# Graph network: fix stages folded into their stages, two semaphore sets in turn, layer 1's rows by columns

**Trace summary.** One profiled execution on the slowest core, in us unless ns is written; L12 is line 12 of the kernel. 1 busy time (PEld: TensorE's weight loads), 2 busy tenths in 40 slices (PEclk: granted clock), 3 DMA queues, 4 the chain that ended last, 5 costly groups with the idle time before them and its releaser, 6 DMA issues. The chain is left out here.

```text
span 4643.4 us, 52239 instructions
## 1 busy us (share of the span) xinstructions
PE 3135.1 (68%) x13816; PEld 2068.1 (45%) x13816; DVE 3349.2 (72%) x7515; ACT 2070.0 (45%) x5449; POOL 2804.8 (60%) x2813
## 2 busy tenths in 40 slices
PE   7247776688882656637888588864767888466663
PEld 2035554466662444424545344443554444244431
DVE  9768887999983777747776376679975666765552
ACT  8147776677773777735666111102431111033331
POOL 0067775777725777657775677740007777257776
PEclk9679999899996666657777687776987777688886
DMA  4057776899974888859998566746976666387772
GB/s 149 24 169 255 251 258 216 249 299 299 295 240 160 298 297 297 281 196 341 353 347 334 165 199 203 208 139 229 374 294 188 205 195 208 92 305 248 242 242 74
DMA packets 609630, 1093.64 MB, mean 236 GB/s; under 512 B 144143, under 2 KB 348759, under 8 KB 608750
## 3 DMA queue, kind: packets, MB, share of 16 engines
q1 hardware_dynamic: 518422, 906.28, 57.9%
q0 software_dynamic: 90912, 184.01, 12.9%
HBM read 544.99 MB, written 583.13 MB: 243 GB/s over the span
## 5 line engine op out<-in xcount | busy, mean ns | idle before, releaser
L1800 PE MATMUL psB<-w,hsT 128*128 128x256 f32 x1568 | 570.6, 491 | 0.0
L2018 POOL DMA_INDIRECT out<-C,node_i x392 | 406.1, 1036 | 223.0 <-issue 114.2
L1775 ACT ACTIVATE hsT<-psA 128x512 f32<-128x512 f32 x224 | 114.8, 542 | 922.6 <-PE psA L1786 920.5
L1735 DVE TENSOR_TENSOR KV<-psB,E 128x512 f32<-128x512 f32 x448 | 277.7, 621 | 325.5 <-PE psB L1800 324.8
L912 POOL DMA_INDIRECT R<-t,src_i x392 | 389.5, 994 | 157.1 <-issue 121.1
L678 POOL DMA_INDIRECT R<-in_x,xidx_i x392 | 392.1, 1000 | 147.8 <-issue 119.3
L912 POOL DMA_INDIRECT R<-t,gl_i x392 | 397.0, 1013 | 122.8 <-issue 119.2
L1367 POOL DMA_INDIRECT R<-t,gl_i x392 | 395.1, 1008 | 123.0 <-issue 119.2
L1669 POOL DMA_INDIRECT H<-c,gl_i x392 | 389.1, 993 | 119.6 <-issue 118.6
L1669 POOL DMA_INDIRECT H<-hx,gl_i x392 | 385.9, 984 | 119.5 <-issue 119.5
L1800 PEld LDWEIGHTS psB<-w,hsT 128*128 128x128 f32 x1568 | 322.2, 231 | 147.9 <-issue 82.9
(11 more groups left out here) (413 smaller groups left out, 7701.3 us busy)
## 6 DMA issues: line engine op xcount, KB each, us to landing
sums<-R SPq DMA_DIRECT2D x224, 448.0 KB, 5.3
t<-O SPq DMA_DIRECT2D x112, 448.0 KB, 3.5
edge_emb<-E SPq DMA_DIRECT2D x112, 448.0 KB, 4.5
E<-edge_emb SPq DMA_DIRECT2D x112, 448.0 KB
vj<-KV SPq DMA_DIRECT2D x112, 448.0 KB
V<-vj SPq DMA_DIRECT2D x112, 448.0 KB, 6.8
t<-O SPq DMA_DIRECT2D x56, 462.0 KB
xe<-R SPq DMA_DIRECT2D x56, 448.0 KB, 4.1
```

Of the source, the lines that this page charges most:

```text
L1735: nc.vector.tensor_tensor(KV[:, v % VB, lo:lo + n, :, :], psB[:, b, 0:n * 2 * P].rearrange("p (j c d) -> p j c d", c=2, d=P), E[:, v % QB, ...
L1800: ins = nc.tensor.matmul(bank[:, j * 2 * P:(j + 1) * 2 * P], hsT[:, v % 2, (lo + j) * P:(lo + j + 1) * P], st.w4[:, conv, 0:2 * P], start= ...
L2018: nc.gpsimd.indirect_dma_start(out[:, :], bass.IndirectOffsetOnAxis(st.node_i[:, t:t + 1], 0), C[:, u % OB, j * P:(j + 1) * P], None, boun ...
```

**Timings so far.**

| what | us |
|---|---|
| median of 3 runs (4626.77 to 4637.3) | 4628.77 |
| profiled execution | 4645.16 |
| its span | 4643.4 |
| layer 1, first link of the sums to the last normalise | 804.5 to 1386.7 |
| fix stage of layer 1, first weight load to the next stage's first load | 1419.42 to 1434.40 |
| fix of layer 2, the same | 1995.01 to 2011.22 |
| fix of the residual stage, the same | 2568.67 to 2584.95 |
| fix of the first attention layer, the same | 3469.21 to 3481.22 |
| fix of the second, to the end of the span | 4631.40 to 4643.4 |

**Reference program.**

```python
def sage_gcn(h, W, b):
    agg = jax.ops.segment_sum(h[edge_src], edge_dst, num_segments=N)
    agg = (agg + h) * inv[:, None]
    return agg @ W + b
h = sage_gcn(feats, W0, b0)
h = jax.nn.relu(_layernorm(h, g0, be0))
h = sage_gcn(h, W1, b1)
h = jax.nn.relu(_layernorm(h, g1, be1))
h = sage_gcn(h, W2, b2)
...
h = transformer_conv(x, src, dst, edge_attr, Wq1, ...)
return transformer_conv(h, src, dst, edge_attr, Wq2, ...)
```

**Patch.** The five fix stages are no stages any more. Each becomes four functions, called at the end of the GpSimd, VectorE, ScalarE and TensorE programs of the stage before it, with semaphores and tiles of their own. GpSimd waits for the stores of the sums before it fetches the heads, and for the stores of the rows before it patches; TensorE waits for the tail. Two sets of 66 semaphores are used in turn: a stage clears the other's set, and the second barrier stands only in the first stage. In layer 1 the two wide operations become seven column operations that stand between the links of the sums; layer 2 keeps the old order (rows_behind).

```diff
 def fresh_semaphores(nc, st, names):
-    assert len(names) <= len(st.pool), len(names)
-    nc.gpsimd.sem_clear(range(st.pool[0].num, st.pool[-1].num + 1))
-    nc.all_engine_barrier()
-    return dict(zip(names, st.pool))
+
+    mine, others = st.pools[st.phase % 2], st.pools[1 - st.phase % 2]
+    assert len(names) <= len(mine), len(names)
+    nc.gpsimd.sem_clear(range(others[0].num, others[-1].num + 1))
+    if st.phase == 0:
+        nc.gpsimd.sem_clear(range(mine[0].num, mine[-1].num + 1))
+        nc.all_engine_barrier()
+    return dict(zip(names, mine))
...
+        fix = layer_fix(nc, st, s, sb, layer, self_e, out_t, [(sem, 16 * (NU // GB)) for sem in kept],
+                        [(sem, 16 * (NU // OB)) for sem in (sto if embed else sto + stx)])
         block = ctx.enter_context(nc.Block())
...
+            fix[0](pool)
...
+                if embed:
+                    rows_between(u)
+                else:
+                    rows_behind(u)
+
+            def scan(u, j):
+                t = u * J + j
+                if t > 0:
+                    before = R[:, u % GB, j - 1, 0:P] if j else R[:, (u - 1) % GB, J - 1, 0:P]
+                    row = R[:, u % GB, j, 0:P]
+                    own.mark(nc.vector.scalar_tensor_tensor(row, before, st.cont[:, t:t + 1], row, ALU.mult, ALU.add))
+
+            def rows_between(u):
+
+                summed = own.n
+                for j in range(J + 1):
+                    done = summed
+                    dve.wait_ge(s["step"], done)
+                    if j < J:
+                        scan(u, j)
+                        summed = own.n
+                    if j > 0:
+                        t = u * J + j - 1
+                        ins = nc.vector.scalar_tensor_tensor(X[:, u % NB, (j - 1) * P:j * P], R[:, u % GB, j - 1, 0:P],
+                                                             st.lastf[:, t:t + 1], L[:, u % LB, (j - 1) * P:j * P],
+                                                             ALU.mult, ALU.add)
+                        if j < J:
+                            own.mark(ins)
+                        else:
+                            ins.then_inc(s["xe"], 1)
+
+            def rows_behind(u):
                 for j in range(J):
-                    t = u * J + j
-                    if t > 0:
...
+                    own.wait()
+                    scan(u, j)
...
             nc.vector.tensor_copy(st.tail[:, :], R[:, (NU - 1) % GB, J - 1, 0:P]).then_inc(s["tail"], 1)
             dve.wait_ge(s["tail"], 1)
+            fix[1](dve)
...
+            fix[2](act)
...
+            fix[3](pe)
...
-def layer_fix_phase(nc, st, layer, self_e, out_t):
+def layer_fix(nc, st, s, sb, layer, self_e, out_t, sums_kept, rows_stored):
...
+    def gpsimd(pool):
+        for sem, n in sums_kept:
+            pool.wait_ge(sem, n)
+        nc.gpsimd.indirect_dma_start(head[:, :], None, st.sums[:, :],
+                                     bass.IndirectOffsetOnAxis(st.fix_self[:, 0:1], 0)).then_inc(got.sem, 16)
...
+        for sem, n in rows_stored:
+            pool.wait_ge(sem, n)
+        pool.wait_ge(f["o"], 1)
+        pool.sem_inc(f["fence"], 1)
...
-        st.pool = [semaphore(f"phase_sem{i}") for i in range(58)]
+        st.pools = [[semaphore(f"phase_sem{k}_{i}") for i in range(66)] for k in range(2)]
...
-        run(layer_fix_phase, 1, st.t0e, st.t1)
         run(sage_phase, 2, st.t1, st.t1, st.t2)
-        run(layer_fix_phase, 2, st.t1, st.t2)
         run(resid_phase)
-        run(resid_fix_phase)
```

More of the change, by code:

```diff
@@ L871, in sage_phase @@
              + [f"rs{k}" for k in range(GB)] + [f"{n}{k}" for n in ("ld", "st", "sx", "lv") for k in range(4)] + [f"{n}{k}" for n, c in (("ms", EB), ("es", XB)) for k in range(c)])
-    s = fresh_semaphores(nc, st, names)
+    s = fresh_semaphores(nc, st, names + [f"fix_{n}" for n in ["c", "fence", "step", "sd", "ve", "nm", "tp", "ht", "y", "o", "tx"]])
     ld, sto, stx, x_in = ([s[f"{n}{k}"] for k in range(4)] for n in ("ld", "st", "sx", "lv"))
@@ L994, in sums @@
                     dve.wait_ge(s["tp"], 2 * (u - NB) + 2)
-                for j in range(J):
-                    t = u * J + j
-                    if t > 0:
[L998 to L1002, removed]
+                if embed:
[26 more added lines that the diff above has]
+            def rows_behind(u):
+                for j in range(J):
+                    own.wait()
+                    scan(u, j)
                 own.wait()
@@ L1236, in _ @@
                     edge_transposes(k - 3)
-def layer_fix_phase(nc, st, layer, self_e, out_t):
+            fix[3](pe)
+def layer_fix(nc, st, s, sb, layer, self_e, out_t, sums_kept, rows_stored):
     aux_in = layer == 1
[L1242 to L1256, removed]
-                                         bass.IndirectOffsetOnAxis(st.fix_self[:, 0:1], 0)).then_inc(got.sem, 16)
[L1258 to L1275, removed]
-            st.put.n += 16
[L1277 to L1326, removed]
@@ new lines, in layer_fix @@
+    f = {n: s[f"fix_{n}"] for n in ["c", "fence", "step", "sd", "ve", "nm", "tp", "ht", "y", "o", "tx"]}
+    head = sb("fix_head", [P, P])
+    own_row = sb("fix_own_row", [P, P])
+    ends = sb("fix_ends", [P, W0COLS])
+    X, SQ, hT, O = (sb(f"fix_{n}", [P, P]) for n in ("X", "SQ", "hT", "O"))
+    x_row, O2 = sb("fix_x_row", [P, P]), sb("fix_O2", [P, P])
+    ve, sd, rs = sb("fix_ve", [P, 1]), sb("fix_sd", [P, 1]), sb("fix_rs", [P, 1])
+    got = st.got
+    def gpsimd(pool):
[3 more added lines that the diff above has]
+                                     bass.IndirectOffsetOnAxis(st.fix_self[:, 0:1], 0)).then_inc(got.sem, 16)
+        nc.gpsimd.indirect_dma_start(own_row[:, :], None, self_e[:, :],
+                                     bass.IndirectOffsetOnAxis(
+                                         st.fix_self[:, 0:1], 0)
+                                     ).then_inc(got.sem, 16)
+        got.n += 32
+        if aux_in:
+            nc.gpsimd.indirect_dma_start(ends[:, :], None, st.t0[:, :],
+                                         bass.IndirectOffsetOnAxis(st.end_node_i[:, 0:1], 0)
+                                         ).then_inc(got.sem, 16)
+            got.n += 16
+        else:
+            nc.gpsimd.indirect_dma_start(x_row[:, :], None, st.xe[:, :],
+                                         bass.IndirectOffsetOnAxis(st.fix_self[:, 0:1], 0)).then_inc(got.sem, 16)
+            got.n += 16
+        for sem, n in rows_stored:
+            pool.wait_ge(sem, n)
+        pool.wait_ge(f["o"], 1)
+        pool.sem_inc(f["fence"], 1)
+        nc.gpsimd.indirect_dma_start(out_t[:, :], bass.IndirectOffsetOnAxis(st.fix_e[:, 0:1], 0), O[:, :], None,
+                                     bounds_check=st.NR - 1, oob_is_err=False).then_inc(st.put.sem, 16)
+        st.put.n += 16
+        if not aux_in:
+            pool.wait_ge(f["tx"], 1)
+            pool.sem_inc(f["fence"], 1)
+            nc.gpsimd.indirect_dma_start(st.t2x[:, :], bass.IndirectOffsetOnAxis(st.fix_e[:, 0:1], 0), O2[:, :],
+                                         None, bounds_check=st.NR - 1, oob_is_err=False
+                                         ).then_inc(st.put.sem, 16)
+            st.put.n += 16
+        pool.wait_ge(st.put.sem, st.put.n)
@@ new lines, in vector @@
+    def vector(dve):
+        own = Chain(dve, f["step"])
+        dve.wait_ge(got.sem, got.n)
+        dve.wait_ge(f["c"], 1)
+        own.link(nc.vector.tensor_tensor(X[:, :], head[:, 0:P], own_row[:, :], ALU.add))
+        own.link(nc.vector.tensor_tensor(X[:, :], X[:, :], st.psA[:, 0, 0:P], ALU.add))
+        own.link(nc.vector.tensor_tensor(SQ[:, :], X[:, :], X[:, :], ALU.mult))
+        own.link(nc.vector.tensor_reduce(ve[:, :], SQ[:, :], AX.X, ALU.add))
+        nc.vector.scalar_tensor_tensor(ve[:, :], ve[:, :], 1.0 / P, st.fix_eps[:, :], ALU.mult,
+                                       ALU.add).then_inc(f["ve"], 1)
+        if aux_in:
+            own.link(nc.vector.tensor_copy(st.end_i[:, :], ends[:, P + 1:P + 2]))
+        dve.wait_ge(f["sd"], 1)
+        own.link(nc.vector.reciprocal(rs[:, :], sd[:, :]))
+        nc.vector.tensor_scalar(X[:, :], X[:, :], rs[:, 0:1], None, ALU.mult).then_inc(f["nm"], 1)
+        if not aux_in:
+            dve.wait_ge(f["o"], 1)
+            nc.vector.scalar_tensor_tensor(O2[:, :], O[:, :], st.fix_inv[:, 0:1], x_row[:, :], ALU.mult, ALU.add
+                                           ).then_inc(f["tx"], 1)
@@ new lines, in scalar, with tensor @@
+    def scalar(act):
+        affine = 0 if layer == 1 else 2
+        act.wait_ge(f["ve"], 1)
+        act.activation(sd[:, :], ve[:, :], ACT.Sqrt).then_inc(f["sd"], 1)
+        act.wait_ge(f["tp"], 1)
+        act.activation(hT[:, :], st.psA[:, 1, 0:P], ACT.Relu, scale=st.gb[:, affine:affine + 1],
+                       bias=st.gb[:, affine + 1:affine + 2]).then_inc(f["ht"], 1)
+        act.wait_ge(f["y"], 1)
```

(241 more changed lines are left out.)

67 lines of the change are left out of this document (removed).

**After the run.** Run time went down by 1.8%.

The changed kernel takes 4558.53 us (4 runs, 4550.26 to 4570.83) against 4633.03 us for the kernel before: 74.5 us less by the medians, a ratio of 0.9821 with an interval of 0.98 to 0.9842. The ratio is not the quotient of these two medians, which is 0.9839; by the ratio the gain is 83 us, 73 to 93 by its interval. Timed a second time, the same kernel came to 0.9877 (0.9854 to 0.99), 57 us, 46 to 68; what is known of the difference is told with the experiments.

A forecast was written before the change was run, and what follows sets the result against it. The prediction took VectorE to pace layer 1, with DMA engines limiting its middle; rows about 45 us, folds about 48 and barriers some 6 gave about 99 us off 4628.8, so 4530 us, range 4500 to 4566.

The forecast's parts named there:

- VectorE set the pace in layer 1: Layer 1: VectorE's 56 units take 582 us, 10.4 us each, and set the pace.
- independent neighbours start every 0.26 us: Weighted stage's alternating pair, carried to layer 1: one operation starts every 0.26 us, as the end overlaps an independent next.
- the fourteen operations: Layer 1 unit: sums and column operations alternating take about 3.7 us, saving 1.15 us a unit, 64 us over 56.
- The step that failed in layer 1: Middle of layer 1: DMA engines 96% busy, so at unchanged load a unit cannot go below about 9.9 us.
- Folding the fixes into their stages: Five fix stages: gathering and first sums skip last stores and two barriers; 8 to 13 us each, about 48 us.
- the list of what remains behind the patch: Folded fixes: the chain of small operations, the patch and its landing remain, limiting savings to 8 to 13 us each.
- The barriers: Start of the other stages: the dropped barrier is worth about 0.6 us each, some 6 us.
- the row term: Layer 1's column operations between the sums: 64 us if VectorE alone limits, counted as about 45 us given DMA load.
- the fold and barrier terms: Stage ends and starts: folding five fixes saves about 48 us, dropping the barriers some 6 us.

**Why the prediction was right in direction, and its terms off.**

The main cause of the gain is the new form and place of layer 1's row operations, seven column operations between the links of the sums: with them alone the kernel took 4573.76 us against 4631.85, 58 us less; the whole change gained 74.5 us when first timed. The rest is the folding of the five fixes, which alone took the kernel to 4599.55 us, 32 us less. The two parts sum to 90 us, and the whole gained 74.5 us (4558.53 against 4633.03) and, timed a second time, 57 us (4575.1 against 4632.45); the forecast was 99 us. By the ratios these are 91 us for the sum of the parts, 83 (73 to 93) and 57 (46 to 68), so the parts add up within the first timing's interval and not within the second's.

- That VectorE set the pace in layer 1 and that independent neighbours start every 0.26 us where chained ones need 0.39 us was right: sums and rows of a unit went from 4.87 to 3.80 us (3.7 us forecast for the fourteen operations), and the unit from 10.26 to 9.2 us. With the seven columns behind the sums instead of between them they took 4.55 us, so 0.75 of 1.07 us are the overlap with the links and 0.32 us the one pass in place of two. The Trainium skill, VectorE: DVE Perf Modes, section "The DRAIN you can't avoid", says that chaining operations without semaphores gains nothing, by a measurement on tensor_copy. The same section of the Trainium skill also says that a next operation that is not held starts earlier. This trace bears out the second and not the first, for 128x128 columns: 0.26 us from start to start where an operation does not wait for the one just before it, 0.39 us where it does.
- The step that failed in layer 1 was that the DMA engines, 96% busy, hold a unit at about 9.9 us or more in the middle of the layer. With layer 1's row operations alone changed a unit took 9.18 us, the DMA share rose to 1.01 and the rate from 298 to 326 GB/s. The share adds up the times of packets, and one above 1 shows that these overlap; 0.96 was a load, not a ceiling. The term was put at 45 us and measured 58 us by that run, 54 us in the layer's own stretch of the first profile.
- The limit next in line was on another engine, and the profile before held it: GpSimd's 392 gathers of layer 1 went out in 516 us, 1.32 us each or 9.24 us a unit, and after the change in 514. Before, GpSimd ran ahead and issued the last gather 76 us before VectorE was done with its sums; after, 24 us. In the second profile of the changed kernel a gather took 1.06 us instead of 1.01 and the unit 9.5 us, so layer 1 gained 36 us (582.6 to 546.3) where it had gained 54. In the middle 400 us of the layer thirteen of them were held among VectorE's column operations for 2.05 to 2.59 us each, 19 us together above the 0.94 us that most take; in the first profile it was one. That GpSimd's issue limits the unit is read from these rows; no run changed the gathers alone.
- Folding the fixes into their stages was put at 48 us, 8 to 13 us a stage. The stages' ends gained 9.9, 4.9, 6.5, 5.8 and 2.8 us, 29.9 us. The step that failed is the list of what remains behind the patch: chain, patch, landing, but not GpSimd's drain at the end of a stage. Before, the stage's drain of 16 to 25 us ran while other engines still worked, and the fix stage's took 0.4 us. Folded, one drain of 4.4 us in layers 1 and 2 (4.5 in the residual stage, 1.5 in the first attention layer, 8.4 in the scatter stage) stands behind the patch: 23.3 us in all. In the scatter stage 8.05 us of it stood on the path before too, ahead of the fix, and the five fix stages' own drains were 2.1 us together, so about 13 of the 18 us that were missing are the drain's. The other 5 us stay open.
- With a drain put ahead of the wait for the stored rows in all five, the end drains fell to 0.4 us or less, the ends by 20.2 us together (some of it a difference between executions), and the kernel took 4543.97 us beside 4575.1 for the changed one on the same chip. So the drain was paid for by the indirect transfers issued since the last one, not by the end of a stage.
- The barriers were put at 6 us. From the last store to layer 1's first load 4.18 us became 3.47 us, so 0.7 us there; from the first attention stage's first load to the next stage's first VectorE operation 528.2 us became 528.5, no gain. This term stays unproven in the whole.

An error of the row term to the low side and one of the fold and barrier terms to the high side partly cancelled: the rows gave 13 us more than the forecast's 45, the folds and barriers 22 us less than its 54. That the range of 4500 to 4566 us held 4558.53 us owes something to this and to luck; it does not hold the 4575.1 us of the second time.

**What to carry to other kernels.**

Before work is moved to the end of a program, list everything that the engine still does there, the sequencer's own instructions too: a drain of GpSimd that was hidden in idle time comes onto the path when the last patch is GpSimd's, and an explicit drain in its waiting time takes it off again. In a chain of dependent short operations, independent ones of like size fit between the links at a lower price: here seven cost 1.09 us between them (3.80 against 2.71) and 1.84 us behind them. A busy share of DMA engines was no floor for the pace here; the issue rate of the queue that feeds the stage was the better sign (9.24 us a unit read before the change, 9.2 and 9.5 us met), though it moves with what VectorE does.

**What the runs showed of the hardware that was not expected.**

- GpSimd's drain takes its time by the indirect transfers issued since the last one: about 400 gathers 4.4 us with all of them landed, about 400 scatters 8.4 us. For few it is about 0.08 us each: 0.14 us with one, 0.21 with two, 0.38 with four, 0.46 with five, 0.54 with six, 1.19 with 14, 1.52 with 18, over the stages of the kernels before and after and of the one with all drains early.
- A gather that GpSimd begins among VectorE's column operations can be held until these are over: fourteen took 2.05 to 2.59 us in the two profiles of the changed kernel, where most take 0.94 us, and all ended 0.89 to 0.90 us into the operation behind the columns. With thirteen of them in one profile and one in the other, the same kernel had its gathers at 1.06 or 1.01 us and its layer 1 at 546 or 528 us.
